# One first load for identity, gamma and input, weights in 256-column pieces, and six zero products in a two-block transformer kernel

**Profiler page.** One profiled execution on the slowest core, in us unless ns is written; L12 is line 12 of the kernel. 1 busy time (PEld: TensorE's weight loads), 2 busy tenths in 40 slices (PEclk: granted clock), 3 DMA queues, 4 the chain that ended last, 5 costly groups with the idle time before them and its releaser, 6 DMA issues.

```text
span 205.5 us, 5325 instructions; the slowest of 8 cores (203.7 to 205.5 us)
## 1 busy us (share of the span) xinstructions
PE 193.2 (94%) x1854; PEld 162.5 (79%) x1854; DVE 164.3 (80%) x581; ACT 145.1 (71%) x398; POOL 81.6 (40%) x110
## 2 busy tenths in 40 slices
PE   7998999997999989899998999999999999999990
PEld 6877887896678988667785867877665999999990
DVE  0469999878699769989999889898892597868863
ACT  2457676754797704899769899969999499756730
POOL 1179305582252160711001100734313656958741
PEclk9999999999999999999999999999999999999997
DMA  5597000999943944003000000170506700390000
GB/s 121 154 214 191 5 2 12 105 111 222 200 79 75 183 109 164 3 0 115 2 3 2 3 0 0 27 242 5 156 3 150 262 2 0 54 344 22 2 27 26
DMA packets 11515, 17.44 MB, mean 85 GB/s; under 512 B 1760, under 2 KB 8416, under 8 KB 11488
## 3 DMA queue, kind: packets, MB, share of 16 engines
q1 hardware_dynamic: 11200, 16.57, 34.4%
q10 hardware_dynamic: 288, 0.52, 1.2%
HBM read 16.27 MB, written 0.82 MB: 83 GB/s over the span
## 4 chain that ended last, share of the span: by engine, by line
PE 60%; DVE 21%; issue 7%; ACT 5%; POOL 4%; POOLq 0%; DVEq 0%; ACTq 0%
PE shared L733 6%; PE shared L598 5%; DVE e L1140 4%; PE outs L718 4%; PE outs L605 4%; PE shared L600 4%; PE shared L599 4%; PE turned L700 4%; DVE e L1152 4%; ACT e L1005 3%; PE scores L790 3%; PE scores L676 2%; PE outs L825 2%; PE turned L806 2%; POOL h_lo L1366 2%
## 5 line engine op out<-in xcount | busy, mean ns | idle before, releaser
L1005 ACT ACTIVATE e<-e,neg_max 128x256 f32<-128x256 f32 x64 | 31.7, 506 | 0.5 <-DVE neg_max L1140 0.5
L968 ACT ACTIVATE pT<-turned 128x512 f32<-128x512 f32 (+1 forms) x48 | 26.1, 594 | 5.2 <-PE turned L806 3.3
L1366 POOL TENSOR_TENSOR h_lo<-pT,h_hi 128x256 fp32r<-128x256 f32 x31 | 22.4, 737 | 8.3 <-ACT h_hi L1044 8.1
L1140 DVE CUSTOM_DVE_ANT_0 e<-scores,bias 128x256 f32<-128x256 f32 x64 | 23.3, 420 | 2.3 <-PE scores L790 2.0
L1152 DVE TENSOR_SCALAR e<-e,inv_sum 128x256 f32<-128x256 f32 x64 | 19.8, 352 | 1.1
L598 PE MATMUL shared<-xT_hi,w_hi 128*128 128x256 f32 x64 | 20.0, 312 | 0.6 <-DVE xT_lo L1094 0.3
L1346 POOL TENSOR_TENSOR rstd<-var_eps,minus_half 128x1 f32<-128x1 f32 (+1 forms) x12 | 7.1, 596 | 31.8 <-DVE var_eps L1175 31.5
L790 PE MATMUL scores<-kT,qT 64*128 64x256 f32 x128 | 18.2, 401 | 1.0 <-DVE neg_max L1140 1.0
L1341 POOL TENSOR_TENSOR experts_lo<-raw,experts_hi 128x384 fp32r<-128x384 f32 x9 | 9.0, 1027 | 24.4 <-ACT experts_hi L937 24.4
L1336 POOL TENSOR_TENSOR e<-e,inv_sum 128x320 f32<-128x320 f32 x16 | 11.1, 720 | 18.1 <-DVE inv_sum L1128 18.0
L599 PE MATMUL shared<-xT_lo,w_hi 128*128 128x256 f32 x64 | 18.0, 282 | 0.0
(11 more groups left out here) (216 smaller groups left out, 570.1 us busy)
## 6 DMA issues: line engine op xcount, KB each, us to landing
bias<-line_scratch SPq DMA_DIRECT2D x16, 192.0 KB, 6.7
raw<-in_w_qkv SPq DMA_DIRECT2D x10, 256.0 KB, 11.1
v<-comb_scratch SPq DMA_DIRECT2D x4, 512.0 KB, 6.7
qT<-comb_scratch SPq DMA_DIRECT2D x4, 512.0 KB, 9.2
raw<-in_experts SPq DMA_DIRECT2D x3, 576.0 KB, 3.8
raw<-in_experts SPq DMA_DIRECT2D x2, 768.0 KB, 4.7
w_out<-in_w_out SPq DMA_DIRECT2D x2, 512.0 KB, 4.5
raw<-in_w_qkv ACTq DMA_DIRECT2D x2, 256.0 KB, 5.2
```

The lines of the kernel that those rows point to most:

```text
L968: act.activation(pT[0:rows, b, part], turned[0:rows, part], ACT.Copy).then_inc(ready.sem, 1)
L1005: ins = act.activation(part, part, ACT.Exp, bias=neg_max[:, b, c:c + 1], scale=-1.0, accum_out=prob_sum[:, b, c:c + 1])
L1140: dve.tensor_tensor_reduce(e[:, b, c * SEQ:(c + 1) * SEQ], scores[:, par, qt * SEQ:(qt + 1) * SEQ], bias[:, half * HALF + 2 * pair + par, ...
L1366: pool.tensor_tensor(h_lo[:, g % RING, :], h[:, g % 3 * SEQ:(g % 3 + 1) * SEQ], h_hi[:, g % RING, :].bitcast(F32), ALU.subtract).then_inc( ...
```

**Old kernel.**

| | us |
|---|---|
| median of 3 runs (lowest, highest) | 206.97 (206.65, 207.47) |
| the profiled execution's own time | 207.3 |
| its span, slowest core (all cores 203.7 to 205.5) | 205.5 |
| TensorE busy | 193.2 (94%) |
| VectorE busy | 164.3 (80%) |
| ScalarE busy | 145.1 (71%) |
| GpSimd busy | 81.6 (40%) |

**Task.**

```python
h = x * rsqrt(mean(x * x) + 1e-6) * gamma               # RMS norm, first block only
q, k, v = split(h @ w_qkv)                              # 128 -> 3 * 1024, 16 heads of 64
a = softmax(q @ concat(mem_k, k).T / 8 + mask) @ concat(mem_v, v)   # windows of 64 tokens, 16 memory keys
x = layernorm(x + a @ w_out)
x = layernorm(x + ffn_fp4(x))                           # weights and activations quantised in blocks of 16
x = layernorm(x + attention_with_position_bias(x))      # full attention over 256 tokens
x = layernorm(x + mixture_of_16_experts_and_a_shared_one(x))
```

**Patch.** Identity, gamma (four copies wide) and the input are one array of 128 rows, laid out by partition, and its first 388 columns are the first load. The first two weight chunks come as four pieces of 256 columns, all on SyncE's queue, and their high and low parts are made by piece; the projections of the first two head pairs wait for the first pieces alone. The zero products are 6 (12 matmul instructions) and not 13 (26). The output is laid out by partition too, and put in order on the host. All later numbers of the timetable move up by two.

```diff
+HEAD = P + 4
+FIRST_CHUNKS = [chunk_of(part, 0) for part in range(2)]
+PIECE = CHUNK // 2
...
-    "rms": (0, 5),
-    "scale": (2, 11),
-    "mem": (9, 32),
-    "turn0": (4, 19),
-    "w0": (1, 3, 6, 15, 16, 20),
-    "qk0": (10, 12, 13, 14, 27, 28, 29, 30, 41, 42, 43, 44, 53, 60, 64, 76),
+    "rms": (0, 7),
+    "scale": (1, 13),
+    "mem": (11, 34),
+    "turn0": (4, 21),
+    "w0": (2, 3, 5, 6, 8, 17, 18, 22),
+    "qk0": (12, 14, 15, 16, 29, 30, 31, 32, 43, 44, 45, 46, 55, 62, 66, 78),
...
-WARMING = 13
+WARMING = 6
...
-        X = sb("X", [P, TOKENS])
-        ident, ident16 = sb("ident", [P, P]), sb("ident16", [P, P], BF16)
+        ident_x, ident16 = sb("ident_x", [P, HEAD + TOKENS]), sb("ident16", [P, P], BF16)
+        ident, gamma, X = ident_x[:, 0:P], ident_x[:, P:P + 1], ident_x[:, HEAD:]
...
-            sp.dma_start(X[:, 0:SEQ].rearrange("p (t d) -> p t d", d=P), x_rows[:, 0:QT, :]).then_inc(x_loaded[0], 16)
-            sp.dma_start(ident[:, :], d["ident"]).then_inc(first_loaded, 16)
-            sp.dma_start(gamma[:, :], d["gamma"]).then_inc(first_loaded, 16)
+            sp.dma_start(ident_x[:, 0:HEAD + SEQ], d["ident_x"][:, 0:HEAD + SEQ]).then_inc(x_loaded[0], 16)
+            for c in FIRST_CHUNKS:
+                sp.dma_start(raw[:, columns(c, 0)], d["w_qkv_0"][:, source(c, 0)]).then_inc(w0_loaded[c, 0], 16)
+            for c in FIRST_CHUNKS:
+                sp.dma_start(raw[:, columns(c, 1)], d["w_qkv_0"][:, source(c, 1)]).then_inc(w0_loaded[c, 1], 16)
...
-            sp.dma_start(X[:, SEQ:].rearrange("p (t d) -> p t d", d=P), x_rows[:, QT:, :]).then_inc(x_loaded[1], 16)
+            sp.dma_start(ident_x[:, HEAD + SEQ:], d["ident_x"][:, HEAD + SEQ:]).then_inc(x_loaded[1], 16)
...
-                        sp.dma_start(out_rows[:, t, :], tile_of(x_in, t)).then_inc(stored, 16)
+                        sp.dma_start(tile_of(out, t), tile_of(x_in, t)).then_inc(stored, 16)
...
-                            pe.wait_ge(first_loaded, 32)
+                            pe.wait_ge(x_loaded[0], 16)
...
-                        if s == 0 and pair == 0:
-                            if kind == "qk0":
-                                pe.wait_ge(*w0_done(chunk_of(part, half)))
-                            else:
-                                pe.wait_ge(*w1_ready.after(("w1", chunk_of(part, half))))
+                        if s == 0 and kind == "qk0" and pair % 2 == 0:
+                            pe.wait_ge(*w0_done(chunk_of(part, half), pair // 2))
+                        elif s == 0 and kind == "qk1" and pair == 0:
+                            pe.wait_ge(*w1_ready.after(("w1", chunk_of(part, half))))
...
-            for c in first_chunks:
-                act.dma_start(raw[:, columns(c)], d["w_qkv_0"][:, source(c)]).then_inc(w0_loaded[c], 16)
-
...
-                    c = at[0]
-                    act.wait_ge(w0_loaded[c], 16)
-                    act.activation(w_hi[:, columns(c)], raw[:, columns(c)], ACT.Copy).then_inc(w_hi_ready.sem, 1)
+                    c, piece = at
+                    act.wait_ge(w0_loaded[c, piece], 16)
+                    act.activation(w_hi[:, columns(c, piece)], raw[:, columns(c, piece)], ACT.Copy).then_inc(w_hi_ready.sem, 1)
...
-                elif kind == "w0" and at[0] in first_chunks:
-                    c = at[0]
+                elif kind == "w0" and at[0] in FIRST_CHUNKS:
+                    cols = columns(*at)
                     dve.wait_ge(*w_hi_ready.after(step))
-                    dve.tensor_tensor(w_lo[:, columns(c)], raw[:, columns(c)], w_hi[:, columns(c)].bitcast(F32), ALU.subtract)\
+                    dve.tensor_tensor(w_lo[:, cols], raw[:, cols], w_hi[:, cols].bitcast(F32), ALU.subtract)\
                        .then_inc(w0_ready["d"].sem, 1)
...
-    x = lay(L0_attn_x).reshape(CORES, TOKENS, P)
+    x = lay(lay(L0_attn_x).reshape(CORES, TILES, P, P), 0, 2, 1, 3).reshape(CORES, P, TOKENS)
+    gamma = np.repeat(lay(L0_attn_gamma).reshape(P, 1), HEAD - P, axis=1)
+    ident_x = [np.concatenate([np.eye(P, dtype=np.float32), gamma, x[c]], axis=1) for c in range(CORES)]
...
-    out = nc.dram_tensor("out_0", (TOKENS, P), F32, kind="ExternalOutput").ap()
+    out = nc.dram_tensor("out_0", (P, TOKENS), F32, kind="ExternalOutput").ap()
```

More of the change, by code:

```diff
@@ L70, in chunk_of, with source, columns @@
     return half * 3 + part
-def source(c):
+FIRST_CHUNKS = [chunk_of(part, 0) for part in range(2)]
+PIECE = CHUNK // 2
+def source(c, piece=None):
     half, part = divmod(c, 3)
-    return slice((part * 2 + half) * CHUNK, (part * 2 + half + 1) * CHUNK)
-def columns(c):
-    return slice(c * CHUNK, (c + 1) * CHUNK)
+    at = (part * 2 + half) * CHUNK
+    return slice(at, at + CHUNK) if piece is None else slice(at + piece * PIECE, at + (piece + 1) * PIECE)
+def columns(c, piece=None):
+    at = c * CHUNK
+    return slice(at, at + CHUNK) if piece is None else slice(at + piece * PIECE, at + (piece + 1) * PIECE)
 def tiles_of(s):
@@ L117, in all_steps @@
     return {
-        "rms": each(seqs), "scale": each(seqs), "mem": each(range(2)), "turn0": each(seqs), "w0": each(chunks), "qk0": pairs, "v0": half_tiles,
+        "rms": each(seqs), "scale": each(seqs), "mem": each(range(2)), "turn0": each(seqs),
+        "w0": [(c, piece) for piece in range(2) for c in FIRST_CHUNKS] + [(c, None) for c in chunks if c not in FIRST_CHUNKS], "qk0": pairs, "v0": half_tiles,
         "S0": half_tiles, "E0": half_tiles, "D0": half_tiles, "T0": half_tiles, "V0": half_tiles, "O0": half_tiles, "P0": each(tiles),
@@ L143 @@
 TIMETABLE = {
-    "rms": (0, 5),
-    "scale": (2, 11),
-    "mem": (9, 32),
[16 rows of a table removed]
[L163 to L171, removed]
[13 rows of a table removed]
[L185 to L190, removed]
[8 rows of a table removed]
+    "rms": (0, 7),
+    "scale": (1, 13),
+    "mem": (11, 34),
[16 rows of a table added]
+    "gate": (107, 111, 191, 192),
+    "upper": (112, 113, 194, 195),
+    "qh": (114, 117, 120, 134, 136, 138, 140, 142, 143, 144, 116, 119, 121, 135, 137, 139, 141, 145, 146, 147, 196,
+         198, 200, 202, 209, 211, 214, 216, 219, 221, 197, 199, 201, 203, 210, 212, 215, 222, 224, 229),
+    "hT": (151, 153, 230, 237),
+    "down": (155, 239),
+    "warm": (9, 10, 24, 25, 82, 89, 109, 110, 115, 133, 158, 159, 168, 169, 206, 207),
+    "norm_ffn0": (156, 242),
+    "line": (57,),
[13 rows of a table added]
+    "gates": (296, 359),
+    "route": (293, 302, 303, 312, 362, 363, 364, 365),
+    "combT": (323, 383),
+    "up": (338, 343, 347, 348, 352, 357, 358, 366, 371, 378, 380, 381, 391, 392, 400, 403, 404, 413, 414, 418, 422,
+         423, 432, 433, 441, 443, 448, 452, 455, 457, 468, 474, 475, 484),
+    "mix": (339, 344, 349, 350, 356, 360, 361, 370, 372, 379, 388, 390, 396, 397, 402, 408, 409, 415, 417, 429, 431,
[8 rows of a table added]
 }
@@ L252, in network @@
     assert len(set(plan)) == len(plan)
-    out_rows = out.rearrange("(t p) d -> p t d", p=P)
-    x_rows = d["x"].rearrange("(t p) d -> p t d", p=P)
     with ExitStack() as ctx:
@@ L267, in marks @@
             return Marks(sem(name), [x for x in plan if x[0] in kinds], per)
-        X = sb("X", [P, TOKENS])
-        ident, ident16 = sb("ident", [P, P]), sb("ident16", [P, P], BF16)
+        ident_x, ident16 = sb("ident_x", [P, HEAD + TOKENS]), sb("ident16", [P, P], BF16)
+        ident, gamma, X = ident_x[:, 0:P], ident_x[:, P:P + 1], ident_x[:, HEAD:]
         mask = sb("mask", [P, 4 * KEYS0], BF16)
-        gamma, mem_k = sb("gamma", [P, 1]), sb("mem_k", [P, 2 * PAIRS * MEM])
+        mem_k = sb("mem_k", [P, 2 * PAIRS * MEM])
         w_hi, w_lo = sb("w_hi", [P, 3 * INNER], F32R), sb("w_lo", [P, 3 * INNER], F32R)
@@ L337, in network @@
         x_loaded = [sem(f"x_loaded{s}") for s in range(SEQS)]
-        first_loaded, mask_loaded, mem_k_loaded, mem_v_loaded = (
-            sem(x) for x in ("first_loaded", "mask_loaded", "mem_k_loaded", "mem_v_loaded"))
-        w0_loaded = [sem(f"w0_loaded{c}") for c in range(CHUNKS)]
+        mask_loaded, mem_k_loaded, mem_v_loaded = (
+            sem(x) for x in ("mask_loaded", "mem_k_loaded", "mem_v_loaded"))
+        w0_loaded = {step[1:]: sem(f"w0_loaded{n}") for n, step in enumerate(x for x in plan if x[0] == "w0")}
         w1_loaded = [sem(f"w1_loaded{c}") for c in range(CHUNKS)]
@@ L349, in network @@
         w_hi_ready = marks("w_hi_ready", ("w0", "w1", "we"))
-        first_chunks = [chunk_of(part, 0) for part in range(2)]
         w0_ready = {who: Marks(sem(f"w0_ready_{name}"),
-                               [x for x in plan if x[0] == "w0" and (x[1] in first_chunks) == (who == "d")])
+                               [x for x in plan if x[0] == "w0" and (x[1] in FIRST_CHUNKS) == (who == "d")])
                     for who, name in (("d", "dve"), ("p", "pool"))}
@@ L383, in bank_of, with w0_done @@
             return shared[:, bank_full.number[step] % 2, :]
-        def w0_done(c):
```

(32 more changed lines are left out.)

**Outcome.** New time over old: 0.9928, so faster.

Over 6 runs each on the same chip the changed kernel took 205.70 us (204.65 to 206.11) and the kernel before 207.01 us (206.42 to 207.47): ratio 0.9928, interval 0.9904 to 0.9952. It is faster by 0.7% by this ratio, and by 1.3 us between the medians. Ratios and intervals in this document are taken over the fast runs of both kernels, so they differ by up to some tenths of a percent from the quotient of the medians beside them (here 0.9937). The profiled execution, the fastest of the six, took 204.65 us; its slowest core has a span of 202.9 us, the others 201.5 us and up.

The account below looks back on a forecast made before the run. The start was taken as bound by the first tokens' load, then one chain of small steps. 2.2 us gained there minus 0.8 us lost later gave 1.4 us, so 205.5 us, range 204.2 to 206.8.

Parts of the forecast that it names:

- the gain at the start: At the kernel's start: the first projection comes at 8.3 us instead of 10.54, about 2.2 us earlier.
- the loss behind it: Between first projection and first exponentials: 0.8 us is lost, where ScalarE had waited 0.96 us for a later weight chunk.
- Step one: Kernel start: bound by the first tokens' load, usable at 6.41 us, then by one chain of small steps.
- Step two: Kernel start: the 194 KB load takes 3.7 us, tokens at about 4.4, first projection at 8.3, about 2.2 us earlier.
- Step three: TensorE before the transposes: 12 zero-product instructions instead of 26 end near 5.6 us, and don't stand in the way.
- Step four: Behind the first projection, at ScalarE's wait for a later weight chunk at 15.43 us: a loss of 0.8 us.
- The other side: TensorE idles before the transposes, slows, stretches projections and scores by up to 3.5 us, ending near 208.2; slower given 0.06.

**Why the prediction was right, and where steps of it missed.**

**The outcome.** The prediction was 205.5 us, a gain of 1.4 us; measured were 205.70 us against 207.01, a gain of 1.3 us. The main cause of the measured outcome is that the first softmax no longer stands behind 13 zero products. In the kernel before its first row maximum came 5.3 us behind the first projection on every core, and the first projection came behind the zero products, which ended at 9.1 to 10.0 us; in the changed kernel the first projection moved from 10.65 to 8.11 us in the median, and the row maximum, now 4.6 us behind the second sequence's tokens on every core, from 15.93 to 14.64. This takes two parts of the change together: tokens, identity and gamma in one load at the head of one queue, and 6 zero products instead of 13. With the 13 zero products put back and every load left as changed the kernel took 206.64 us against 206.69 (ratio 1.001). With 6 zero products in the kernel before and nothing else it took 206.92 us against 206.69 (1.0011). Neither half alone brings a gain that can be told from zero; the whole change has 0.9928. That the forecast of 1.4 us came so near is in part luck: the gain at the start was taken too small (2.2 us, measured 2.5) and so was the loss behind it (0.8 us, measured 1.2).

**Step one: the tokens' load bounds the start. Wrong, and read from one core.** The prediction read this from the profiled core, where the tokens were there at 6.41 us. Even there the scaled tokens were ready at 8.60 us, 0.4 us before the transposes. On four of the eight cores the tokens were there at 4.3 to 4.5 us and scaled by 6.7, and still every core made its transposes only when the zero products ended, near 9 us or later. The chain of waits of the kernel before said so too: it begins with 7.97 us of zero products. The run with the 13 zero products put back shows it outright: tokens there at 3.66 us in the median, and no gain. With 6 zero products alone the late loads took their place: on six cores TensorE waited 1.8 to 3.8 us for gamma.

**Step two: the merged load is there near 4.4 us and the first projection starts 2.2 us earlier, at 8.3. Right in kind, small in size.** The tokens were there at 3.4 to 3.9 us, and the first projection came at 7.3 to 8.3 us. The high part of the transposed tokens moved by 2.5 us in the median of the cores. Two things in the loads matter here. No second queue works beside them: with the same merged load but 512 KB of weights on a second queue beside it the tokens were there at 4.3 to 7.7 us and the kernel took 209.60 us against 207.44 (ratio 1.0135). And three loads are one: with tokens, identity and gamma as three loads on one queue, the weights behind them and 6 zero products, the tokens themselves were early (3.0 to 3.2 us), but the first weights came at 6.3 to 7.5 us, and the kernel took 207.30 us against 206.52. The traffic there fell to 5 GB/s between 2.80 and 3.40 us. Whether gamma's 4-byte rows did this, or only the weights' issue, 1.02 us later behind two more loads, no run parts. Behind one merged load, with whole chunks, the first weights came at 4.2 to 5.8 us.

**Step three: the zero products end near 5.6 us and don't stand in the way. Wrong, at no cost.** The 12 instructions ended between 5.4 and 6.7 us, since all 12 ran near 0.43 us each on most cores. The prediction had counted seven in the 1.5 us from 4.50 as if they ran there alone; a window counts each instruction that reaches into it, only five of the seven started in it, and in the kernel before they still started 0.43 us apart up to 5.2 us. On four cores the transposes started at 6.46 us, right behind them, with the scaled tokens ready for up to a microsecond. It cost nothing at the first row maximum, because the second tokens, and not the first projection, set that on every core.

**Step four: 0.8 us is given back at a later weight chunk. Right that loads take a part back, wrong in place and size.** No row and no run shows a loss of 0.8 us. What the runs show in its place: in the medians 2.5 us was gained at the transposes and 1.3 us was left at the first row maximum, so 1.2 us was given back. It was not the chunk that ScalarE waits for at 15.43 us. The second sequence's tokens were asked for at 3.53 us and landed 6.60 us later; GpSimd took the power for them at 11.00 us, ahead of the low part of the third chunk, which so started only at 11.65 us, and the value projection and the scores stood behind it (core 6). With the 256 KB of the third chunk not loaded these tokens were taken up 1.6 us earlier, the first row maximum came 1.5 us earlier, and the kernel took 203.16 us against 206.69 (ratio 0.984). A later weight chunk did hold the step behind the row maximum on two cores: there ScalarE waited 2.4 and 2.5 us for one, and the first exponentials came 2.6 and 2.3 us behind the row maximum instead of 1.3 to 1.5.

**The other side: TensorE idle and back at the slow pace, 208.2 us. It did not come, but it was close by.** In the changed kernel the granted clock is 1.00 from 6 to 14 us on all cores, and the transposes follow the zero products with at most 0.3 us of idle time. Where the shorter zero products met later loads, it came on some cores: with the weights on the other queue TensorE stood idle for 3.2 us on one core, the clock was then 0.50 from 10 to 14 us, the first projections' matmuls started 0.21 us apart instead of 0.12, and the kernel took 209.60 us against 207.44.

**The pieces and the output.** With whole chunks and the old output the kernel took 205.69 us against 206.69 (0.9955, 0.9928 to 0.9981). Most of the gain does not need them; whether they add 0.3% can't be told from these runs.

**What stays open.** In the profiled executions the median core is 1.0 to 1.3 us ahead up to 40 us and 2.1 us ahead from 53 us on. The other executions do not bear out the second part. The profiled execution of the kernel before has waits of TensorE on four of its cores, between 43 and 50 us, for nothing that the profile names; the longest, 1.48 us, is on the core that ended last:

```profile
49.98 0.27 PE L700 MATMUL turned<-ident,e 128*80 128x128 f32 x1 [1.48 <-issue]
```

No core of the changed kernel shows one of 0.5 us or more. The profiled median core with the 13 zero products put back is also 0.5 us ahead from there on, with no gain in the time. Over all runs on one chip the median span of a core was 203.8 us in the kernel before, 203.8 with the 13 zero products put back and 202.4 with whole chunks and the old output; over the six runs of the changed kernel it was 202.45. That is a lead of 1.35 us, near the 1.29 us at the first row maximum, and not 2.1. The two profiled executions are 2.6 us apart (spans of 205.5 and 202.9 us), twice the gain. What the unnamed waits are stays open.

**What to carry to other kernels.**

Matmuls on zeros ahead of the first real one were a bridge here, which had to end when the data came: 13 of them with early data gave 206.64 us against 206.69, and 6 with late data 206.92. Shorten them together with the load that they wait for, and look at all cores and at every small operand (here a gamma of 0.5 KB), since the time is that of the slowest core, and here two cores whose TensorE stood idle for 3.3 and 3.8 us behind too few zero products went on at a granted clock of 0.50, with the projections' matmuls 0.21 us apart instead of 0.12. Put what the first step needs into one load at the head of one queue (here the tokens were then there at 3.4 to 3.9 us instead of 4.3 to 6.9), and then look at what the second step waits for: in the changed kernel that is the second sequence's tokens, behind 0.9 MB of other loads.

**What the runs showed of the hardware.**

- With tokens, identity and gamma (128 rows of 4 bytes) as three loads ahead of the weights on one queue there was nearly no traffic for 0.6 us (1 to 34 GB/s on the eight cores, 2.80 to 3.40 us), and the first 256 KB of weights came 2.0 us later in the median than behind one merged load. Their issue was 1.02 us later; whether the small rows have a share in the rest is not shown.
- Tokens (128 KB) at the head of the only queue in use were there at 3.0 to 3.2 us on every core; in the kernel before, with 512 KB on a second queue beside them, they were there at 4.3 to 6.9 us, by core.
- The first 12 zero products took 4.3 to 5.5 us, 26 of them 7.9 to 8.8 us, while the windows of the profile gave a granted clock of 1.00 for both: the slow first pace (0.42 to 0.43 us from start to start up to 5.2 us and 0.21 to 0.22 from 5.5 us on, core 5 of the kernel before) is seen in the instructions, not in that column.
